# Projections and attention of a graph transformer layer moved from a front stage into its edge loop

**Profile.** The page is one execution under the profiler, slowest core; times in us unless marked ns, Lnnn a source line. Parts: engine busy times, 40 slices in busy tenths (PEclk is TensorE's granted clock), DMA queues, the critical chain, the costliest instruction groups (busy, mean ns, idle before and its releaser), DMA issues.

```text
span 2413.0 us, 57447 instructions
## 1 busy us (share of the span) xinstructions
PE 1973.0 (82%) x18755; PEld 1639.0 (68%) x18755; DVE 1645.8 (68%) x3955; ACT 932.7 (39%) x2128; POOL 1373.4 (57%) x1483
## 2 busy tenths in 40 slices
PE   6996776777777677777768999999999999961697
PEld 4665555566665566656656888888888888851466
DVE  6886777777766676667653677677666767656664
ACT  6883222222222222222215565555556565620231
POOL 4665666666777777777743455455545554530412
PEclk9998888888999999999988999999999999985799
DMA  3334555555555555555540010111011101110300
GB/s 115 113 114 130 162 179 181 168 180 161 152 148 153 146 152 147 151 148 152 147 120 1 23 43 26 43 39 41 29 43 39 39 30 42 41 63 26 116 21 28
DMA packets 167954, 232.50 MB, mean 96 GB/s; under 512 B 40113, under 2 KB 129969, under 8 KB 167904
## 3 DMA queue, kind: packets, MB, share of 16 engines
q0 software_dynamic: 40816, 112.57, 16.0%
q1 hardware_dynamic: 112976, 106.46, 14.1%
q10 hardware_dynamic: 14112, 12.85, 1.7%
HBM read 181.66 MB, written 50.12 MB: 96 GB/s over the span
## 4 chain that ended last, share of the span: by engine, by line
PE 50%; DMA 11%; issue 10%; DVE 8%; POOL 8%; ACT 2%; DVEq 1%; SPq 1%; ACTq 0%; POOLq 0%
PE ps L1039 22%; POOL arena L605 7%; DMA arena<-gather_table,arena 6%; PE ps L968 6%; PE ps L1022 6%; PE ps L1051 5%; DMA arena<-in_ea 3%; PE ps L1139 3%; PE ps L1152 3%; PE ps L1009 2%; PE ps L948 1%; DMA arena<-in_src 1%; ACT arena L760 1%; PE ps L1067 1%; DVE arena L1294 1%
## 5 line engine op out<-in xcount | busy, mean ns | idle before, releaser
L605 POOL DMA_INDIRECT arena<-gather_table,arena x784 | 756.7, 965 | 286.3 <-issue 216.7
L968 PE MATMUL ps<-arena 128*128 128x128 f16 x6272 | 433.0, 234 | 233.8 <-DVE arena L1294 117.5
L968 PEld LDWEIGHTS ps<-arena 128*128 128x128 f16 x6272 | 401.1, 106 | 308.3 <-DVE arena L1294 154.9
L1039 PE MATMUL ps<-arena,big 128*128 128x256 f16 x4800 | 537.0, 273 | 0.0
L1039 PEld LDWEIGHTS ps<-arena,big 128*128 128x128 f16 x4800 | 470.5, 98 | 60.4 <-issue 0.3
L760 ACT ACTIVATE arena<-ps 128x512 f16<-128x512 f32 x392 | 215.9, 595 | 715.3 <-PE ps L948 687.1
L630 POOL TENSOR_TENSOR arena<-arena 128x512 f32<-128x512 f32 x150 | 202.7, 1351 | 272.8 <-ACT arena L788 267.7
L782 ACT ACTIVATE arena<-ps,arena 128x256 f32<-128x256 f32 x400 | 172.0, 495 | 393.6 <-PE ps L1022 186.6
L1294 DVE SCALAR_TENSOR_TENSOR arena<-ps,arena 128x512 f16<-128x512 f32 x392 | 252.2, 683 | 84.5 <-ACT arena L760 83.0
L1302 DVE TENSOR_TENSOR acc<-ps,acc 128x512 f32 x196 | 134.5, 686 | 189.7 <-PE ps L968 186.1
L948 PE MATMUL ps<-arena 64*128 64x256 f32 x1568 | 211.5, 389 | 0.0
(11 more groups left out here) (182 smaller groups left out, 2680.3 us busy)
## 6 DMA issues: line engine op xcount, KB each, us to landing
arena<-in_ea SPq DMA_DIRECT2D x196, 128.0 KB
arena<-gather_table,arena POOLq DMA_INDIRECT x784
chosen_rows<-arena SPq DMA_DIRECT2D x48, 256.0 KB, 2.3
arena<-in_wall SPq DMA_DIRECT2D x16, 512.0 KB, 5.1
split_weights<-arena SPq DMA_DIRECT2D x16, 512.0 KB
arena<-in_x SPq DMA_DIRECT2D x49, 128.0 KB, 2.1
xn_rows<-arena SPq DMA_DIRECT2D x49, 128.0 KB, 1.9
gather_table<-arena SPq DMA_DIRECT2D x49, 128.0 KB, 1.7
```

Of the source, the lines that this page charges most:

```text
L605: g.indirect_dma_start(xg[:, e, :], None, table, bass.IndirectOffsetOnAxis(idx[:, e:e + 1].bitcast(mybir.dt.uint32), 0))\
L968: i_ = mm(psS[j % 2][:, c * W:(c + 1) * W], rows, oh[j % 2][:, e, :], start=e == 0 and part == 0, stop=e == GE - 1 and part == 1)
L1039: i_ = mm(pZ[b][:, k * NW:(k + 1) * NW], w2[:, a_, c * H + j * P:c * H + (j + 1) * P], aT1[:, b_, c * NW:(c + 1) * NW], start=c == 0 and a ...
```

**Timings so far.**

| | before |
|---|---|
| time, median of 3 | 2412.81 us |
| profiled execution, time / span | 2414.85 / 2413.0 us |
| PE (TensorE) busy | 1973.0 us, 82% |
| DVE (VectorE) busy | 1645.8 us, 68% |
| ACT (ScalarE) busy | 932.7 us, 39% |
| POOL (GpSimd) busy | 1373.4 us, 57% |
| granted TensorE clock, mean | 0.931 of full speed |
| chain that ended last | PE 50%, DMA 11%, issue 10%, DVE 8%, POOL 8% |

**Task.**

```python
xn = layernorm(x)
# edge branch
e   = relu(edge_attr @ ee_w1 + ee_b1) @ ee_w2 + ee_b2      # 64 -> 256 -> 256, also for one self loop per node
agg = segment_sum(xn[src] + e, dst)
h   = (1 + eps) * xn + agg
h   = relu(ln(h @ w1 + b1)); h = relu(ln(h @ w2 + b2))     # 256 -> 1024 -> 1024
gnn = relu(ln(xn + h @ w3 + b3))
# linear attention, 8 heads of 32
q, k, v = elu(xn Wq)+1, elu(xn Wk)+1, xn Wv
mix = (q @ (k^T v)) / (q . sum(k)) @ Wproj + bproj          # context k^T v over all nodes
x   = x + gnn + mix
# the half of the rows with the highest router weight gets an FFN of its own
x   = x + ffn(layernorm(x))
```

**Patch.** The front keeps only what the gathers need. It loads, normalizes and splits the rows in batches of 7 tiles and stores the table; the sums start at zero instead of at the tile's own terms. Keys, values, queries and the context are made in the first 33 iterations of the edge loop (3 tiles in every 2 iterations), from rows that are loaded and normalized again, one at a time. Iteration 33 turns the context into the mixing matrix and starts the splitting of weights. From iteration 34 on the attention of 4 tiles goes with each iteration, in three steps spread over the groups; denominators are made for 8 heads instead of 256 columns, then widened and transposed. All large weights of the node stage are loaded during the last two iterations. The bias of the hidden rows is written into the PSUM bank by ScalarE instead of added by a product, the scatter window has one bank instead of two, and each iteration's first hidden group is made before the last scatter of the one before. In the node stage the constant part of the bias is added on the sums, and GpSimd adds the output bias of the attention. The diff, cut:

```diff
 def gps_kernel(nc, A, out, pl):
 
     f32, f16, i32 = mybir.dt.float32, mybir.dt.float16, mybir.dt.int32
@@ -127,13 +119,21 @@
     NT, GPT, TPB, PPB = pl.nt, pl.gpt, pl.gpt * GE, pl.gpt * GE // PE2
...
+    TURN = 3
...
+        def edge_turns(eng, project, last_project, between, attend, plain):
+
+            project(0)
+            with eng.Fori(1, PAIRS) as d:
+                project(d)
+            last_project(2 * PAIRS)
+            between(FIN)
+            attend(ATT, 0)
+            attend(ATT + 1, GPT)
+            with eng.Fori(ATT + 2, ATT + NT // GPT) as i:
+                attend(i, GPT * (i - ATT))
+            for i in range(ATT + NT // GPT, NT):
+                m = GPT * (i - ATT)
+                if m < NT + DEEP:
+                    attend(i, m)
+                else:
+                    plain(i)
+
...
+            def load(b):
+                ge(sp, s.xn_done, BATCH * (b - 1))
+                sp.dma_start(xs[b % 2], x_tiles[:, b * BATCH:(b + 1) * BATCH, :]).then_inc(s.x_in[b % 2], 16)
...
+            for b in range(NBATCH):
+                if b + 2 < NBATCH:
+                    load(b + 2)
+                sp.wait_ge(s.tab_done, b + 1)
+                sp.dma_start(table_tiles[:, b * BATCH:(b + 1) * BATCH, :], tab[b % 2]).then_inc(s.tab_stored[b % 2], 16)
...
+            def power(b):
+
+                pool.wait_ge(s.var_done, b + 1)
+                g.tensor_tensor(rsnm[:, b * BATCH:(b + 1) * BATCH, 0:1].rearrange("p a b -> p (a b)"), ve[b % 2],
+                                mh[:, 0:1].broadcast_to((P, BATCH)), ALU.pow).then_inc(s.rs_done, 1)
+
+            def biased(b):
+
+                pool.wait_ge(s.xn_done, BATCH * (b + 1))
+                g.tensor_tensor(xb[b % 2], xb[b % 2], b2row.unsqueeze(1).broadcast_to((P, BATCH, C)), ALU.add)\
+                    .then_inc(s.xb_done, 1)
+
+            power(0)
+            for b in range(NBATCH):
+                if b + 1 < NBATCH:
+                    power(b + 1)
+                biased(b)
...
+                    pool.wait_ge(s.xmix_in, 16 * (r + 1))
+                    for t in range(n):
+                        g.tensor_tensor(xmix[:, t, :], xmix[:, t, :], bprow, ALU.add).then_inc(s.xmix_done, 1)
...
+            def normalize(b):
+                act.wait_ge(s.nm_done, b + 1)
+                ge(act, s.tab_done, b - 1)
+                for k in range(BATCH):
+                    t = b * BATCH + k
+                    a_.activation(xb[b % 2][:, k, :], xs[b % 2][:, k, :], ACT.Identity, bias=rsnm[:, t, 1:2],
+                                  scale=rsnm[:, t, 0:1]).then_inc(s.xn_done, 1)
+
+            def high(b):
+                act.wait_ge(s.xb_done, b + 1)
+                ge(act, s.tab_stored[b % 2], 16 * (b // 2))
+                a_.activation(tab[b % 2][:, :, 0:C], xb[b % 2], ACT.Copy).then_inc(s.hi16_done, 1)
+
+            normalize(0)
+            for b in range(NBATCH):
+                if b + 1 < NBATCH:
+                    normalize(b + 1)
+                high(b)
...
+            def seed(j, q):
+                n = q * PPB + j
+                ge(act, s.lo_done, n - 3)
+                a_.activation(psH[j % 4].rearrange("p (a b) -> p a b", b=C),
+                              b1row.unsqueeze(1).broadcast_to((P, PE2, C)), ACT.Copy).then_inc(s.seeded, 1)
+
...
+                    seed(1, q)
...
-                    if mix is not None and j == 3:
-                        mix(i)
-                    if prep and j == 4:
-                        act.wait_ge(s.ws_mid, 3 * (i + 1))
-                        ge(act, s.ws_stored, 16 * i)
-                        a_.activation(wsp[:, 0, :], wst, ACT.Copy, scale=WS).then_inc(s.ws_hi, 1)
+                    if j + 2 < PPB:
+                        seed(j + 2, q)
+                    elif ahead:
+                        seed(j + 2 - PPB, q + 1)
                     act.wait_ge(s.hid_done, n + 1)
                     ge(act, s.scat_done, q * GPT + j // 2 - 1)
                     a_.activation(hm[j % 4][:, 0, :], psH[j % 4], ACT.Relu).then_inc(s.hi_done, 1)
...
+            def take_kvq(t):
+                act.wait_ge(s.kv_ready, t + 1)
+                ge(act, s.kq_step, 4 * t)
+                a_.activation(ek, psKV[:, 0:C], ACT.Exp, scale=1 / WS).then_inc(s.ek_done, 1)
+                ge(act, s.ctx_done, t)
+                a_.activation(vs[:, :, 0:P], psKV[:, C:2 * C].rearrange("p (a b) -> p a b", b=P), ACT.Copy,
+                              scale=1 / WS).then_inc(s.v_done, 1)
+                act.wait_ge(s.q_ready, t + 1)
+                a_.activation(eq, psQ, ACT.Exp, scale=1 / WS).then_inc(s.eq_done, 1)
+
+            def project(d):
+                t = TURN * d
+
+                def slot(r):
+                    if r == 2:
+                        take_kvq(t)
+                    if r == 4:
+                        take_kvq(t + 1)
+                    if r == 7:
+                        take_kvq(t + 2)
+                    if r == 1:
+                        take_x(t + 1, 1, d + 1)
+                    if r == 4:
+                        take_x(t + 2, 0, 2 * d + 2)
+                    if r == 6:
+                        take_x(t + 3, 0, 2 * d + 3)
+
+                edges(2 * d, 2 * d, isinstance(d, int) and d == 0, slot=slot)
+                edges(2 * d + 1, 2 * d + 1, slot=lambda j: slot(j + GPT))
+
...
+            def load_pieces():
+                act.wait_ge(s.q2_done, NT)
+                act.wait_ge(s.ws_stored, 16 * w_pieces)
+                for dst_, src_ in pieces:
+                    act.dma_start(dst_[:], src_).then_inc(s.wts_in, 16)
...
-                       eb1[h * ED:(h + 1) * ED, :, :], start=True, stop=False)
+                pe.wait_ge(s.seeded, n + 2)
                 for e in range(PE2):
                     for h in range(2):
                         i_ = mm(psH[(2 * j + h) % 4][:, e * C:(e + 1) * C],
                                 ea[h * ED:(h + 1) * ED, j, e * P:(e + 1) * P], ee1[h * ED:(h + 1) * ED, :],
-                                start=False, stop=e == PE2 - 1)
+                                start=False, stop=e == PE2 - 1, skip_group_check=True)
                         if e == PE2 - 1:
                             i_.then_inc(s.hid_done, 1)
...
-                ge(pe, s.ev_done, n - 1)
+                ge(pe, s.ev_done, n)
...
-                            i_ = mm(psS[j % 2][:, c * W:(c + 1) * W], rows, oh[j % 2][:, e, :],
+                            i_ = mm(psS[:, c * W:(c + 1) * W], rows, oh[j % 2][:, e, :],
...
+            def edges(i, q, head=False, ahead=True, early=None, late=None):
+                if head:
+                    hidden(0, q)
+                for j in range(GPT):
+                    if early is not None:
+                        early(j)
+                    if j + 1 < GPT:
+                        hidden(j + 1, q)
+                    elif ahead:
+                        hidden(0, q + 1)
+                    if late is not None:
+                        late(j)
+                    scatter(j, q)
+
+            def project(d):
+                t = TURN * d
+
+                def early(r):
+                    if r in (0, 2, 5):
+                        transposes(t + (0, 2, 5).index(r))
+
+                def late(r):
+                    if r in (1, 3, 6):
+                        project_rows(t + (1, 3, 6).index(r))
+                    if r in (2, 4, 7):
+                        context(t + (2, 4, 7).index(r))
+
+                edges(2 * d, 2 * d, isinstance(d, int) and d == 0, True, early, late)
+                edges(2 * d + 1, 2 * d + 1, False, True, lambda j: early(j + GPT), lambda j: late(j + GPT))
...
+            def attend(i, m):
+
+                def early(j):
+                    if live(m + j, 0):
+                        a = m + j
+                        ge(pe, s.rcp_step, 3 * a)
+                        for c in range(CC):
+                            i_ = mm(psD, qT[:, ds(a * C + c * P, P)], ksb[:, c, :], start=c == 0, stop=c == CC - 1)
+                        i_.then_inc(s.d_ready, 1)
+
+                    if live(m + j, 1):
+                        a = m + j - 1
+                        pe.wait_ge(s.rcp_step, 3 * (a + 1))
+                        ge(pe, s.q2_done, a)
+                        for c in range(CC):
+                            i_ = nc.tensor.transpose(psRc[:, c * P:(c + 1) * P], rcpx[:, c * P:(c + 1) * P], ident[:])
+                        i_.then_inc(s.r_ready, 1)
+                    if live(m + j, 2):
+                        a = m + j - 2
+                        pe.wait_ge(s.q2_done, a + 1)
+                        ge(pe, s.xm_done, a)
+                        for c in range(CC):
+                            i_ = mm(psO, q2[:, c * P:(c + 1) * P], mixw[:, c, :], start=c == 0, stop=c == CC - 1)
+                        i_.then_inc(s.o_ready, 1)
+
+                edges(i, i, ahead=i < NT - 1, early=early)
+
+            project(0)
```

(188 more changed lines are left out.)

625 lines of the change are left out of this document (260 added, 365 removed).

**After the run.** The edit saved 4.3% of the run time.

| | before | after |
|---|---|---|
| time, median of 4 | 2411.61 us | 2305.97 us |
| ratio, 95% interval | | 0.9567 (0.9548 to 0.9585) |
| profiled execution, span | 2413.0 us | 2301.9 us |
| first gather starts | 202.4 us | 122.1 us |
| last gather starts | 1241.9 us | 1123.6 us |

The account below looks back on a forecast made before the run. The prediction took GpSimd's starting of gathers to bound the edge loop, with a floor of about 965 us for 49 iterations. Its sum was 2413 - 115 (front) + 28 (loop) + 3 (node phase, tail) = 2329 us; predicted 2330, range 2265 to 2400.

Parts of the forecast that it names:

- the front: Stage before the first gather: 7 batches with start and tail end near 85 us instead of near 200, 115 us earlier.
- the loop: Edge loop: 693 + 329 + 41 = 1063 us against about 1035 before, entered in the sum as 28 us more.
- 17.1 us busy: First 33 loop iterations: TensorE's work per iteration with projections added, up from 15.4 us; said to still fit.
- 33 at 21 us: First 33 loop iterations, with the projections: 21 us allowed for each, 693 us together.
- those with attention at 23.5 us: 14 loop iterations with 4 tiles' attention: TensorE 20.9 us, VectorE about 22 us busy; 23.5 us allowed each, 329 us together.
- 7 x 0.82 us: Front: GpSimd's work for a batch of 7 tiles, with VectorE and ScalarE needing about the same.
- 2.3 us of TensorE for a tile's attention: Attention iterations: TensorE's cost per tile, four times on top of 11.7 us, giving 20.9 us an iteration.
- The other way that the forecast had named: Loop: one window bank chains VectorE's waits, 2.5 to 3 us more in each of 49 iterations, about 2425 us; slower overall 0.07.
- the forecast had 3 us more: Node phase and tail: 3 us longer, as GpSimd adds the output bias there.

**Why the prediction was right, and which of its steps were wrong.**

The forecast was 2330 us (2265 to 2400), faster with a chance of 0.90; measured were 2305.97 us, from 2411.61 us. Direction and range held. Two of its terms were wrong in opposite directions and partly cancelled, so that the closeness of the number is partly luck: the front, by 35 us (115 us forecast, 80.3 measured), and the loop, by 66 us (28 us more forecast, 38.0 us less measured).

**The main cause.** The work that left the front found a place in the loop for nothing, because the start of gathers on GpSimd sets the loop's pace: 0.95 us each and 0.30 us between them, 16 an iteration, 20.0 us. This is read from the traces and no run changed the gathers, but it fits both kernels: the new work made TensorE busier, 16.9 us an iteration instead of 15.4, and the pace did not rise (20.21 us in the last 31 iterations before, 20.06 after). The front's end, the first gather, came 80.3 us earlier (202.4 to 122.1 us), and the 33 iterations that took over the projections ran at 20.06 us, TensorE being busy 556.3 / 33 = 16.9 us of them. The forecast had said that they would fit, with 17.1 us busy, and still allowed 21 us. That an earlier first gather is worth about its own time is shown by three runs that changed the front alone: with it 9.0, 15.5 and 21.4 us earlier, the kernel was 7.2, 13.8 and 22.6 us faster. The other parts of the change (the bias written by ScalarE, the denominators for 8 heads, the additions in the node stage) were not run alone.

**The mechanism of the second cause was not forecast.** The loop was put at 1063 us; it took 1001.5 us by its gathers, against 1039.5 before. The step that failed was to price iterations above what they cost: 33 at 21 us, which took 662.0 us instead of 693, and those with attention at 23.5 us, of which 13 took 267.7 us instead of 305.5. The gain over the kernel before has another source. There the first 17 iterations took 23.2 us each. The forecast named that number only as that of the iterations that split weights and did not ask what the extra 3 us waited for; its sum priced every iteration anew, and they dropped out of it without a reason. It was a queue order: SyncE waited for a split chunk and sent 512 KB ahead of the edge indices, and GpSimd ran out of indices. The change moved this traffic behind an iteration's last edge load, and to the loop's last 16 iterations. With that order alone in the kernel before, the time was 2368.82 us instead of 2413.03 us, 44.2 us less with the same bytes and work, and GpSimd's wait for indices fell from 54.9 to 8.4 us. The front's 80.3 and these 44.2 us are more than the 111.1 us by which the profiled spans differ; the rest was given back, as told below.

**The front was forecast at 85 us and took 122.1 us.** The step that failed was to sum an engine's work per batch (7 x 0.82 us) and take the engines as overlapping. From the third batch on, the batches ran one behind another at 15.2 us: statistics, power, scales and normalize of one batch, high and low half of the batch before, and only then the next statistics. Two changes of order, statistics one batch ahead and each load ahead of the store before it, brought a batch to 9.95 us, the first gather to 100.7 us and the time to 2283.33 us; the statistics alone gave 2298.82 us. Another piece of the 15.2 us is the scales, an instruction of 7 elements a partition that took 3.32 us, since it started just behind a 3.35 us addition of GpSimd. With GpSimd held back until it was done, and nothing else changed, it took 0.17 us and the kernel 2292.19 us. This gain does not add to the one before: with both reorderings the scales take 0.15 us already, and a low half stands behind GpSimd's addition in their place.

**The attention phase was forecast at 23.5 us an iteration and took 20.6 us.** TensorE was busy 232.1 / 13 = 17.9 us there (forecast 20.9) and VectorE 242.0 / 13 = 18.6 us (forecast 22). The forecast's 2.3 us of TensorE for a tile's attention stand in no row; on its own base of 11.7 us an iteration, what was measured is about 1.6 us (6.2 us an iteration for 49 / 13 tiles). It also missed what the hidden group made ahead over the iteration's end is worth. Without it the 13 iterations took 23.5 us each and the kernel 2346.71 us, 40.7 us more. It gave nothing to the projection iterations, which stayed at 20.0 to 20.3 us. The other way that the forecast had named, one window bank instead of two with 2.5 to 3 us more in every iteration, did not come: TensorE waited 20.1 us in all for the window addition from 140 to 780 us, and 9.7 us in the attention phase. Without the group made ahead it did come there: from 850 to 1080 us TensorE waited 41.3 us for that addition, up to 5.6 us at a time.

**Given back.** One iteration took 31.7 us, 11 us more than its neighbours, where ScalarE issued 26 loads in one run, 24 of them of 256 KB, and did nothing else for 16.95 us; GpSimd idled 12.0 us of it for late indices. Spreading them gave 2301.41 us, too little to be told from noise, so how much of this is the issue and how much the transfers is open. From the last gather to the node stage's first large product it took 29.8 us instead of 19.6. The timeline of the kernel after shows where, though no run isolates it:

```profile
1127.09 3.57 PE L1022 MATMUL ps<-arena 128*128 128x128 f16 x32 [4.09 <-DVE acc L1409]
...
1131.63 3.57 PE L1022 MATMUL ps<-arena 128*128 128x128 f16 x32 [0.97 <-DVE acc L1409]
1135.34 0.69 DVE L1409 TENSOR_TENSOR acc<-ps,acc 128x512 f32 x1 [3.85 <-PE ps L1022]
1135.95 1.21 DVE L1426 SCALAR_TENSOR_TENSOR arena<-arena 128x1024 f16<-128x1024 f32 x1
1140.45 0.27 DVE L1546 MEMSET arena<- 128x256 uint32 x1 [3.29 <-DMA split_weights<-arena]
```

Up to the end of the last window addition it took 5.5 us more than before: the last two groups of scatter products (L1022) wait 4.09 and 0.97 us for window additions, and take 3.57 us each instead of 1.95. Then come 3.5 us more. The last weight chunk is split only in the last iteration, and the node stage starts when VectorE has finished it (L1426) and its store has landed, which took 3.29 us; before the change the splitting was over within the loop's first 17 iterations. From the first large product on the kernel was 3.0 us shorter, where the forecast had 3 us more.

**What to carry to other kernels.**

Find the engine that sets a loop's pace from the period of its own instructions, and look for iterations that miss that period: their excess can be a wait, and here it was an order of issues on a queue, not work. Preparation that is moved to a loop's end should be finished before its last iteration, since its store is otherwise waited for behind the loop. Work that moves into such a loop is free up to the slack of the other engines, as long as no chain crosses the iteration's end; one group made ahead over that end was worth 2.9 us an iteration here once the slack was used. A batched stage with two buffers still runs serially if an engine comes to the first step of the next batch only behind the final step of the one before; add up the chain around the loop, not the busiest engine.

**What the runs showed of the hardware that was not expected.**

- VectorE's instruction with two SBUF inputs stood still for the length of a GpSimd instruction that had started 0.05 us earlier: 3.32 us against 0.17 us. By the Trainium skill, "SBUF — State Buffer", section "Who interferes with whom", such a VectorE instruction reads its second input through the interface that it shares with GpSimd, so it contends with a GpSimd instruction that reads SBUF; the interface is an exclusive lock, and the order of issue decides who is blocked. The trace agrees. In the run with both reorderings, a subtraction of 2.02 us took 4.67 us in the same way, behind the addition at 67.15 us. It went the other way round too: with the statistics alone moved ahead, GpSimd's power of 7 elements a partition took 3.19 us instead of 1.48 where it started 0.17 us behind VectorE's subtraction of 2.02 us.
- An index load of 4 KB was slow on a queue that had just been given a 512 KB store, a 512 KB load and two edge loads of 128 KB: issued at 394.92 us, 2.8 us behind the 512 KB load, it let the waiting gather start only at 400.36 us. Two other loads of 4 KB in that trace landed 1.7 us after their issue.
- Issuing 24 loads of 256 KB in a row held ScalarE's instruction stream for 16.17 us, 0.67 us a load. Single issues of the run took 0.35 to 2.28 us, median 0.48; ScalarE's loads of 128 KB elsewhere in that trace had a median of 0.35 us.
Behind the last gather of the kernel after, where TensorE had stood idle for 4.09 us, it was 0.50, and 32 scatter products took 3.57 us against 1.95 us at 1.00 before the change.
